# Four pairs of PSUM banks by a fixed table, and a new order inside a step, in a fused two-layer convolution kernel

### Which function is being tuned?

```python
sign = jnp.where(weight >= 0, 1.0, -1.0)                     # layer 0: binary 3x3 convolution
x = x + conv3x3(_gn(x), sign * alpha)                        # x is [32, 64, 112, 112]; _gn is a group norm, 32 groups
h = jnp.einsum('oc,bchw->bohw', w_in, _gn(x))                # layer 1: 64 -> 256 channels
f = jnp.fft.rfft2(patches_8x8(h)) * fft_filt                 # filter on every 8x8 patch
h = unpatch(jnp.fft.irfft2(f, s=(8, 8)))
h = conv3x3_depthwise(h, w_dw)
x1, x2 = jnp.split(h, 2, axis=1)
x = x + jnp.einsum('oc,bchw->bohw', w_out, gelu(x1) * x2)    # 128 -> 64 channels
```

### What was edited?

The eight banks become four pairs (slots). A table fixes for every stage of a step the slot it writes; the six units of the interpolation go to slots 2, 0, 2, 3, 2, 2. The order inside a step is rewritten on all engines: on TensorE the first two `widened`, the parts 0 and 1, the parts 2 to 4 and the parts 5 and 6 of `evaluated` now follow one another, the fourth group of `widened` comes ahead of the third, and the `interpolated` units sit between other neighbours. The waits that were inside `interpolated` move to the step. VectorE's list follows the same order; ScalarE and GpSimd are reordered in the same manner, and the last strip's two residuals come after its three gates (not shown).

```diff
-        BANK_P, BANK_Q = 0, 2
-        BANK_Y = (4, 6)
-        EARLY_BANKS = (BANK_P, BANK_Q, BANK_Y[0], BANK_Q, BANK_Y[0])
-        FILL_BANKS = (BANK_Y[0], BANK_Y[1], BANK_Y[0])
-        Y = [PS[:, bank:bank + IMGS, 0:EXT * YC].rearrange("p i (r c) -> p i r c", c=YC) for bank in BANK_Y]
-        Z_HEAD = PS[:, BANK_Y[1] + 1, 0:3]
-        Z_STEP = PS[:, BANK_P, 508:511]
+        SLOT = (0, 2, 4, 6)
+        EARLY_BANKS = (SLOT[0], SLOT[1], SLOT[2], SLOT[1], SLOT[2])
+        FILL_BANKS = (SLOT[3], SLOT[2], SLOT[2])
+        Y_SLOT = {(0, 0): 2, (0, 1): 0, (1, 0): 2, (1, 1): 3, (2, 0): 2, (2, 1): 2}
+        Z_HEAD = PS[:, SLOT[3] + 1, 0:3]
+        Z_STEP = PS[:, SLOT[3], 508:511]
         LAST = (PAIRS - 1, STRIPS - 1)
+
+        def y_of(b, s, third, half):
+
+            bank = SLOT[1] if (b, s) == LAST and (third, half) == (2, 1) else SLOT[Y_SLOT[third, half]]
+            return PS[:, bank:bank + IMGS, 0:EXT * YC].rearrange("p i (r c) -> p i r c", c=YC)
...
-        def unit_before(b, s, third):
-
-            if third:
-                return b, s, third - 1
-            if s:
-                return b, s - 1, YB - 1
-            return (b - 1, STRIPS - 1, YB - 1) if b else None
+        HF_ORDER = (0, 1, 3, 2)
+
+        def gate_kept(b, s, third):
+
+            if s < STRIPS - 1:
+                return act_c1, c_count(b, s + 1, third)
+            return dve_y1, YB * (b * STRIPS + s) + third + 1
...
+                    filtered(b, s, 0, SLOT[0])
                     if up:
                         carried0(*up, 0)
-                    filtered(b, s, 0, BANK_Q)
+                    filtered(b, s, 1, SLOT[1])
                     if done:
-                        residual(*done, BANK_P)
+                        residual(*done, SLOT[3])
                     if more and t == GROUP1_STEP:
                         groups_1(n + 1)
-                    filtered(b, s, 1, BANK_Q)
                     if fill:
                         stats_1(n + 1, FILL[0] - 1)
                         convolved(n + 1, FILL[0], FILL_BANKS[0])
+                    weighted(b, s, 0, SLOT[0])
+                    weighted(b, s, 1, SLOT[2])
+                    filtered(b, s, 3, SLOT[1])
                     if up:
                         carried1(*up, 0)
-                    weighted(b, s, 0, BANK_P)
-                    weighted(b, s, 1, BANK_Q)
-                    if up:
-                        carried0(*up, 1)
                         gated(*up, 0)
                     if conv:
-                        convolved(n + 1, conv_strips(t)[0], BANK_Q)
+                        first, second = conv_strips(t)
+                        convolved(n + 1, first, SLOT[3])
+                        stats_1(n + 1, first)
                     if more and t == GROUP1_STEP:
                         shift_1(n + 1)
-                    filtered(b, s, 2, BANK_P if conv else BANK_Q)
-                    weighted(b, s, 2, BANK_Q if conv else BANK_P)
+                    if up:
+                        carried0(*up, 1)
                     if conv:
-                        stats_1(n + 1, conv_strips(t)[0])
-                    weighted(b, s, 3, BANK_P if conv else BANK_Q)
+                        convolved(n + 1, second, SLOT[0])
                     if fill:
                         stats_1(n + 1, FILL[0])
                         convolved(n + 1, FILL[1], FILL_BANKS[1])
+                    filtered(b, s, 2, SLOT[1])
+                    weighted(b, s, 2, SLOT[3])
+                    weighted(b, s, 3, SLOT[0])
                     if up:
                         carried1(*up, 1)
-                    if conv:
-                        convolved(n + 1, conv_strips(t)[1], BANK_Q)
-                    filtered(b, s, 3, BANK_P)
-                    if up:
                         carried0(*up, 2)
+                    if fill:
+                        stats_1(n + 1, FILL[1])
+                    weighted(b, s, 4, SLOT[1])
+                    if up:
                         gated(*up, 1)
                     if conv:
-                        stats_1(n + 1, conv_strips(t)[1])
-                    weighted(b, s, 4, BANK_Q)
+                        stats_1(n + 1, second)
                     if up:
                         carried1(*up, 2)
                         gated(*up, 2)
                     if fill:
-                        stats_1(n + 1, FILL[1])
-                    weighted(b, s, 5, BANK_Q)
-                    if fill:
                         convolved(n + 1, FILL[2], FILL_BANKS[2])
                         stats_1(n + 1, FILL[2])
+                    weighted(b, s, 5, SLOT[1])
                     if more and t == GROUP1_STEP - 1:
                         channels_1(n + 1)
-                    weighted(b, s, 6, BANK_P)
+                    weighted(b, s, 6, SLOT[3])
...
-                before = unit_before(b, s, third)
-                if before is None:
-                    pe.wait_ge(dve_conv, STRIPS + EARLY)
-                elif half == 0:
-                    pe.wait_ge(act_y0, y_free(*before))
-                elif before[1] < STRIPS - 1:
-                    pe.wait_ge(act_c1, c_count(before[0], before[1] + 1, before[2]))
-                else:
-                    pe.wait_ge(dve_y1, YB * (before[0] * STRIPS + before[1]) + before[2] + 1)
                 for j in HALVES[third]:
                     col = max(j * HALF_P, third * YC)
                     end = min(j * HALF_P + HALF_EXT, (third + 1) * YC)
@@ -1037,7 +1033,7 @@
                         for img in range(IMGS):
                             rows = slice(img * 64, (img + 1) * 64)
                             last = nc.tensor.matmul(
-                                Y[half][:, img, :, col - third * YC:end - third * YC],
+                                y_of(b, s, third, half)[:, img, :, col - third * YC:end - third * YC],
...
+                    widened(b, s, 0, SLOT[0])
+                    if i:
+                        pe.wait_ge(dve_v, NV * i - 1)
+                    else:
+                        pe.wait_ge(dve_conv, STRIPS + FILL[0] - 1)
+                    widened(b, s, 1, SLOT[1])
+                    if up:
+                        if i > 1:
+                            pe.wait_ge(*gate_kept((i - 2) // STRIPS, (i - 2) % STRIPS, 2))
+                        else:
+                            pe.wait_ge(dve_conv, STRIPS + EARLY)
                         interpolated(*up, 0, 0)
-                    if not i:
-                        pe.wait_ge(dve_conv, STRIPS + FILL[0] - 1)
-                    else:
-                        pe.wait_ge(dve_v, NV * i - 1)
-                    widened(b, s, 0, BANK_Q)
                     if i:
                         pe.wait_ge(dve_v, NV * i)
                     if more and t == GROUP1_STEP:
                         groups_1(n + 1)
                     if done:
-                        projected(*done, BANK_P)
+                        projected(*done, SLOT[3])
+                    if fill:
+                        convolution(n + 1, FILL[0], FILL_BANKS[0])
                     pe.wait_ge(dve_hf, 4 * i + 1)
-                    widened(b, s, 1, BANK_Q)
-                    if fill:
-                        pe.wait_ge(dve_conv, (n + 1) * STRIPS + FILL[0])
-                        convolution(n + 1, FILL[0], FILL_BANKS[0])
-                    if up:
-                        interpolated(*up, 0, 1)
+                    evaluated(b, s, 0, SLOT[0])
+                    if up:
+                        pe.wait_ge(act_y0, y_free(*up, 0))
+                    else:
+                        pe.wait_ge(dve_conv, STRIPS + FILL[0])
+                    evaluated(b, s, 1, SLOT[2])
                     if done:
                         pe.wait_ge(dve_out, done[0] * STRIPS + done[1] + 1)
                     if more and t == GROUP1_STEP:
                         pe.wait_ge(dve_grp1, (n + 1) * 4 + 1)
-                    evaluated(b, s, 0, BANK_P)
+                    if fill:
+                        pe.wait_ge(dve_conv, (n + 1) * STRIPS + FILL[0] + 1)
+                    if front:
+                        transposed(n, t, SLOT[3])
                     pe.wait_ge(dve_hf, 4 * i + 2)
-                    evaluated(b, s, 1, BANK_Q)
-                    if up:
-                        interpolated(*up, 1, 0)
-                    pe.wait_ge(dve_v, NV * i + 1)
-                    if front:
-                        transposed(n, t, BANK_P)
-                    pe.wait_ge(dve_v, NV * i + 2)
+                    widened(b, s, 3, SLOT[1])
+                    if up:
+                        pe.wait_ge(dve_v, NV * i + 1)
+                        interpolated(*up, 0, 1)
                     if conv:
                         first, second = conv_strips(t)
-                        convolution(n + 1, first, BANK_Q)
                         pe.wait_ge(act_xT, n * STRIPS + t + 1)
-                        widened(b, s, 2, BANK_P)
```

(216 more changed lines are left out.)

4 lines of the change are left out of this document (removed).

### What does the profiler show before the change?

One profiled execution on the slowest core, in us unless ns is written; L12 is line 12 of the kernel. 1 busy time (PEld: TensorE's weight loads), 2 busy tenths in 40 slices (PEclk: granted clock), 3 DMA queues, 4 the chain that ended last, 5 costly groups with the idle time before them and its releaser, 6 DMA issues.

```text
span 707.8 us, 25299 instructions; the slowest of 8 cores (702.3 to 707.8 us)
## 1 busy us (share of the span) xinstructions
PE 635.9 (90%) x11196; PEld 369.3 (52%) x11196; DVE 579.2 (82%) x747; ACT 416.8 (59%) x576; POOL 465.9 (66%) x233
## 2 busy tenths in 40 slices
PE   0149999989999999899999999999999999999985
PEld 0126766455555555445555555555555555555542
DVE  3858975778888888768778988898888888888894
ACT  0145555546666677865554766666666667776652
POOL 0035444558777887867566677777777778777773
PEclk9999999999999999999999999999999999999998
DMA  8897644100000030221000000000000000000001
GB/s 251 279 254 203 163 107 107 27 3 25 29 29 28 30 106 28 80 61 55 23 29 9 22 28 29 32 25 29 29 29 29 29 28 24 8 28 30 29 28 57
DMA packets 17539, 43.11 MB, mean 61 GB/s; under 512 B 3254, under 2 KB 11288, under 8 KB 17432
## 3 DMA queue, kind: packets, MB, share of 16 engines
q1 hardware_dynamic: 17432, 41.50, 19.6%
HBM read 15.57 MB, written 12.85 MB: 40 GB/s over the span
## 4 chain that ended last, share of the span: by engine, by line
PE 69%; DVE 15%; issue 6%; DMA 5%; ACT 2%; POOL 2%; SPq 1%; POOLq 0%; DVEq 0%; ACTq 0%
PE PS L1013 18%; PE PS L999 13%; PE PS L971 13%; PE PS L1039 11%; PE PS L1052 7%; PE PS L988 6%; DVE v L787 6%; DVE hf L777 5%; DMA X<-in_x 3%; DMA S<-halves 2%; DVE X L752 2%; POOL v_lo L500 1%; DVE bn L760 1%; SPq L391 1%; ACT v_hi L582 1%
## 5 line engine op out<-in xcount | busy, mean ns | idle before, releaser
L500 POOL TENSOR_TENSOR v_lo<-v,v_hi 128x1024 f16<-128x1024 f32 x196 | 415.8, 2139 | 150.5 <-ACT v_hi L582 148.0
L582 ACT ACTIVATE v_hi<-v 128x1024 f16<-128x1024 f32 x196 | 204.3, 1054 | 168.6 <-DVE v L787 144.1
L787 DVE TENSOR_TENSOR v<-PS,smul 128x1024 f32<-128x1024 f32 x196 | 234.1, 1217 | 8.5 <-PE PS L1013 2.5
L1013 PE MATMUL PS<-hf,c_nodes 64*64 64x512 f32 (+1 forms) x1792 | 201.3, 552 | 10.2 <-DVE hf L777 8.7
L1039 PEld LDWEIGHTS PS<-c_ext,v_hi 64*128 64x128 f16 x3360 | 100.4, 93 | 66.6 <-issue 53.3
L777 DVE TENSOR_TENSOR hf<-PS,mult 128x1024 f32<-128x1024 f32 x112 | 121.6, 1086 | 12.3 <-PE PS L999 12.0
L999 PE MATMUL PS<-win_sb,xf 64*128 64x256 f32 x784 | 114.5, 405 | 5.9 <-issue 1.7
L1039 PE MATMUL PS<-c_ext,v_hi 64*128 64x60 f16 (+2 forms) x3360 | 114.7, 186 | 5.6 <-POOL v_lo L500 1.9
L1039 PE MATMUL PS<-c_ext,v_lo 64*128 64x60 f16 (+2 forms) x3360 | 113.3, 185 | 0.0
L971 PE MATMUL PS<-S,csign 128*64 128x448 f16 (+2 forms) x1068 | 101.5, 349 | 10.5 <-DMA S<-halves 10.2
L1039 PEld LDWEIGHTS PS<-c_ext,v_lo 64*128 64x128 f16 x3360 | 99.3, 93 | 6.3
(11 more groups left out here) (50 smaller groups left out, 390.4 us busy)
## 6 DMA issues: line engine op xcount, KB each, us to landing
S<-halves SPq DMA_DIRECT2D x104, 114.0 KB, 2.3
X<-in_x SPq DMA_DIRECT2D x12, 896.0 KB, 10.1
out_x<-X SPq DMA_DIRECT2D x23, 448.0 KB, 2.5
X<-in_x SPq DMA_DIRECT2D x4, 448.0 KB, 14.1
out_x<-X SPq DMA_DIRECT2D x3, 392.0 KB, 2.5
out_x<-X SPq DMA_DIRECT2D x2, 504.0 KB, 2.7
S<-halves SPq DMA_DIRECT2D x4, 228.0 KB, 4.1
hf<-in_x SPq DMA_DIRECT2D x1, 896.0 KB, 6.0
```

Source lines behind the costliest of these rows:

```text
L500: nc.gpsimd.tensor_tensor(v_of(v_lo, at), v32_of(b, s, at), v_of(v_hi, at), ALU.subtract).then_inc(pool_vlo, 1)
L582: nc.scalar.activation(v_of(v_hi, at), v32_of(b, s, at), ACT.Copy).then_inc(act_vhi, 1)
L787: nc.vector.tensor_tensor(v32[:, v_buf(b, s, at)], PS[:, bank:bank + 2, :].rearrange("p i (k c) -> p i k c", c=C2), smul[:].unsqueeze(1).u ...
L1013: last = nc.tensor.matmul(PS[img * 64:(img + 1) * 64, bank + patch, col:col + (k1 - k0) * C2], c_nodes[own, which * 64:(which + 1) * 64], ...
```

### How long did it take before?

| what | value |
|---|---|
| median of 3 runs | 710.37 us (709.25 to 713.79) |
| the profiled execution's own time, its span on the slowest core | 709.81 us, 707.8 us |
| TensorE (PE) busy | 635.9 us, 90% of the span |
| VectorE (DVE) busy | 579.2 us, 82% |
| GpSimd (POOL), ScalarE (ACT) busy | 465.9 us (66%), 416.8 us (59%) |
| PE, DVE busy in 200 to 250 us | 49.20, 44.18 of 50 us |
| PE, DVE busy in 400 to 450 us | 49.23, 43.53 of 50 us |
| chain that ended last, by engine | PE 69%, DVE 15%, issue 6%, DMA 5% |

### Did it help?

Faster: a run takes 5.5% less time than it did.

The kernel takes 672.5 us (669.5 to 673.69) against 710.99 us before on the same chip: a ratio of 0.9448, 95% interval 0.9425 to 0.9471, 38.5 us less.

What follows compares the result with a forecast made beforehand. TensorE was taken to bound the 28 steps; waits, handovers and fewer turns gave 0.6 to 1.0 us less a step, taken as 0.72, times 28 is 20 us, start and last strip next to nothing: 690 us, between 678 and 704.

Steps and rivals of the forecast that it cites:

- What bounds it: In the 28 steps TensorE is the bound, busy 49.2 of 50 us; only waits and turns can go.
- The waits for VectorE: In each step, 0.56 us of TensorE waits at two places and some 0.1 to 0.2 us at other handovers.
- 0.41: Part 2 of `evaluated` takes 1.39 us to part 3's start; two unhindered parts take 1.95; so 0.41 us is wait.
- The 0.15 us ahead of `projected`: The `widened` ahead of `projected` takes 1.12 us, an equal one 0.97; 0.15 us is a wait for pair P.
- The turns: In each step's TensorE list, five turns fewer between kinds of matmul (18 become 13), counted within 0.6 to 1.0 us.
- The sum: Waits, handovers and turns give 0.6 to 1.0 us less a step; 0.72 taken, times 28 is 20 us.
- The first step and the end: The start is unchanged; it and the last strip give next to nothing.
- The other side: VectorE's tighter list delays `weighted`; TensorE waits 0.5 us more per step, 724 us; slower by over 1%: 0.07.

Runs made afterwards that it cites:

- VectorE light: VectorE's products after `widened` and `evaluated` made on half of the 256 channels; kernel before: 687.06 us, ratio 0.9659; changed kernel: 665.51 us, ratio 0.9374.

### Why the prediction missed on the size

The forecast was 690 us, between 678 and 704, and the kernel takes 672.5. The direction was right, and so was where the time would come from: TensorE's waits for VectorE and its turns from one kind of matmul to another. The step that failed is the price: 0.72 us a step, which by its own reading is what the waits alone came to, with nothing in it for the turns. A plain step (one without a layer 0 convolution) fell by 1.32 us, 0.79 us of it waits and 0.53 us turns. Besides, the first step and the end together lost 5.6 us, where the sum held 0.72 us for a step and next to nothing for the end.

- **What bounds it.** It said that TensorE bounds the steps, and that the change could only take waits and turns between kinds of matmul out of its list. That held: the matmuls are the same 11196, and halving VectorE's large products (those after `widened` and `evaluated`) in the changed kernel leaves its plain step at 17.83 us.
- **The waits for VectorE.** It read them from distances between starts, 0.56 us at two places and 0.1 to 0.2 us at others, 0.66 to 0.76 us a step. With the same products halved in the old kernel, with the old order and banks, a step falls from 19.15 to 18.36 us: 0.79 us. This is the main cause, 60% of the 1.32 us by which a step fell. The largest single wait, part 3 of `evaluated` for the pair of PSUM banks that a `widened` group had just filled, is 0.54 us and not 0.41: the base of 0.98 us a part was half of a modelled length, and by starts two parts in a run take 1.88 us. The 0.15 us ahead of `projected` were a wait only in part: with VectorE light that `widened` group still takes 1.04 us where it took 1.13, so 0.09 us were the wait, and the rest belongs to the turn into `projected`. Two other waits, 0.13 and 0.10 us, stood ahead of the `widened` group behind `transposed` and of the step's first; these four are 0.86 us, and other distances grew by 0.07 us when they went. The largest wait put back into the new kernel costs 0.58 us a step and about 18 us in the whole.
- **The turns: the step that failed.** It gave "five turns fewer in a step (18 become 13)" no price of their own; under the upper end of its 0.6 to 1.0 us a step the waits leave 0.24 to 0.34 us for them, and in the 0.72 us that it took they leave next to nothing. They are four (17 become 13) and worth 0.53 us, 40% of the gain: with VectorE light in both kernels the steps take 18.36 and 17.83 us. Three turns put back into the new order, with VectorE light, cost 0.38 us. Both give 0.13 us a turn on the mean. The trace of before held a price already: two parts of `evaluated` take 1.89 us in a run, and one that stands alone takes 1.02.
- **The sum.** From 0.6 to 1.0 us it then took 0.72, times 28 steps, below the middle of its own range. A plain step fell by 1.32 us, over the end of that range; 28 times the 0.60 us between them is 17 us, and the forecast was 17.5 us too high.
- **The first step and the end.** The start was rightly left out (0.5 us). The first step, in which convolutions are woven in while the pipeline fills, lost 3.5 us and not 0.7; with VectorE light the old kernel does it in 22.81 us instead of 25.25, so 2.4 of the 3.5 us were waits for VectorE there as well. The end, which was to give next to nothing, lost 2.1 us from the last step's first `weighted` on: the last `projected` waited 2.69 us for VectorE's last gate before and waits 0.54 us now that the gates come ahead of the residuals. With VectorE light in both kernels these are 2.70 and 0.54 us, so it is the order and not VectorE's load.
- **The other side.** It feared that VectorE's tighter list would delay the products after `evaluated`. VectorE is busy for 46.1 to 47.4 of 50 us now, but no wait for it is left in a plain step. Between the `widened` group just ahead of part 2 of `evaluated` and the next use of its pair TensorE has two parts of `evaluated` now, about 1.7 us, and had one before, 0.86 us, while VectorE's product takes 1.23 us.

What share of the waits went by the table and what share by the order was not tried: the new order asks for pairs that the old table does not have free.

### What carries over to other kernels?

Where a trace shows TensorE 98% busy, take the distance from start to start of each group of matmuls, compare it with the same group where nothing could hold it, and count the differences: here 1.32 us went from a step of 19.15 us, of which the profile showed only 0.37 us as idle (TensorE busy for 18.79 of 19.16 us). Price both a wait for a bank and a turn between kinds of matmul from such distances, and add them in full if the engine that bounds the step has no slack elsewhere. When banks are given out by a table, put enough other groups between the filling of a bank and its next use to cover what empties it (here one part of 0.86 us was too little for a product of 1.23 us, and two were enough), and let groups of one kind follow one another.

### What did the runs show of the hardware?

Most turns between kinds of matmul cost TensorE about 0.1 to 0.2 us that no row shows as idle: with VectorE's large products halved a part of `evaluated` is 0.86 us within a run (2.74 less 1.88) and 1.02 alone. A unit of `interpolated` takes 0.55 us ahead of `widened`, which uses the array in the same 64 by 128 tiles, as long as ahead of another unit (two take 1.09), so that turn costs nothing; ahead of other shapes it takes 0.63 to 0.65.

The Trainium skill, in TensorEngine Tiling (Array Packing), section Tiling Modes, has it that a change of tiling mode, not just of tile, drains TensorE. By that rule alone only changes of shape would cost, and of the four turns that went three are such. The trace agrees for `interpolated` (0.55 against 0.63 to 0.65 us). For `widened` it agrees in part: ahead of another `widened` a group takes 0.86 us (1.83 less 0.97), ahead of another shape 1.04 to 1.08, but ahead of `interpolated`, of the same shape and float16 in place of float32, 0.97, so there a turn cost 0.11 us without a change of shape. What in the turn costs it was not taken apart.

The other surprise: VectorE can be busy for 95% of a stretch (47.37 of 50 us) and hold TensorE in none of its plain steps.
